# Self-attention: q and k turned as fp32 and split on leaving PSUM, with Q's turns between K's turn and P's

**Trace summary.** The page is one execution under the profiler, slowest core; times in us unless marked ns, Lnnn a source line. Parts: engine busy times, 40 slices in busy tenths (PEclk is TensorE's granted clock), DMA queues, the critical chain, the costliest instruction groups (busy, mean ns, idle before and its releaser), DMA issues. The chain is left out here.

```text
span 523.6 us, 9062 instructions; the slowest of 8 cores (516.2 to 523.6 us)
## 1 busy us (share of the span) xinstructions
PE 404.7 (77%) x3262; PEld 267.4 (51%) x3262; DVE 375.7 (72%) x753; ACT 291.9 (56%) x758; POOL 244.8 (47%) x243
## 2 busy tenths in 40 slices
PE   1477897879998899988986752786767756598994
PEld 0124464545655556555754521454534545477883
DVE  4568778877688876877577647789876996875442
ACT  3362587764678644777564025554665548646442
POOL 1073437742467334763315461754675465133442
PEclk9986999989999899999999885788988888999997
DMA  8706221202220020000000073110223051000000
GB/s 242 218 34 139 66 49 55 61 25 61 62 63 22 2 100 24 22 2 9 2 0 1 0 141 108 32 50 11 49 59 76 23 158 31 2 12 1 1 21 20
DMA packets 18972, 26.90 MB, mean 51 GB/s; under 512 B 2800, under 2 KB 13520, under 8 KB 18656
## 3 DMA queue, kind: packets, MB, share of 16 engines
q1 hardware_dynamic: 18928, 26.33, 18.7%
HBM read 24.52 MB, written 1.80 MB: 50 GB/s over the span
## 5 line engine op out<-in xcount | busy, mean ns | idle before, releaser
L830 PE MATMUL proj<-wkv_hl,c_hl 128*128 128x512 f16 x384 | 97.0, 397 | 10.9 <-DVE a_rot_q L795 3.5
L445 ACT ACTIVATE k_sq<-bridge 128x128 f16<-128x128 f32 x128 | 38.0, 300 | 52.4 <-DVE bridge L587 52.4
L830 PEld LDWEIGHTS proj<-wkv_hl,c_hl 128*128 128x128 f16 x384 | 37.3, 101 | 52.6 <-issue 14.9
L405 POOL TENSOR_TENSOR p_f<-p_f,p_scl 128x1028 f32<-128x1028 f32 x16 | 40.6, 2538 | 44.2 <-DVE p_scl L709 44.2
L1462 PE MATMUL a_proj<-a_wqkv,nT 128*128 128x512 f16 x126 | 36.6, 443 | 11.7 <-DVE nT L1415 9.4
L515 ACT ACTIVATE p_f<-s_n,s_min 128x257 f32<-128x257 f32 x64 | 32.0, 501 | 7.5 <-DVE s_min L686 7.5
L1842 POOL TENSOR_TENSOR m_h<-m_hf,m_h 128x512 f16<-128x512 f32 x18 | 21.9, 1214 | 27.4 <-ACT m_h L1864 27.4
L1160 POOL TENSOR_TENSOR a_s<-a_s,a_pscl 128x512 f32<-128x512 f32 x8 | 9.1, 1141 | 52.7 <-DVE a_pscl L1402 52.7
L374 POOL TENSOR_SCALAR k_ms<-k_ss 128x8 f32<-128x8 f32 x16 | 3.1, 196 | 63.7 <-ACT k_sq L445 63.6
L830 PE MATMUL proj<-wq_hl,nT 128*128 128x512 f16 x96 | 24.6, 408 | 10.3 <-DVE wq_hl L151 5.3
L880 PE MATMUL score<-kT,qT 128*128 128x257 f16 x192 | 26.9, 276 | 6.7 <-DVE s_min L686 6.4
(11 more groups left out here) (288 smaller groups left out, 1113.4 us busy)
## 6 DMA issues: line engine op xcount, KB each, us to landing
c_in<-in_ctx SPq DMA_DIRECT2D x16, 256.0 KB, 3.1
w_stage<-in_a_Wqkv SPq DMA_DIRECT2D x6, 512.0 KB, 5.0
w_stage<-in_Wo SPq DMA_DIRECT2D x4, 512.0 KB, 5.6
w_stage<-in_a_Wo SPq DMA_DIRECT2D x4, 512.0 KB, 8.0
a_v<-v_rows SPq DMA_DIRECT2D x32, 64.0 KB, 2.1
w_stage<-in_Wq SPq DMA_DIRECT2D x3, 512.0 KB, 7.8
biases<-in_bq SPq DMA_DIRECT2D x1, 1024.0 KB, 12.6
biases<-in_a_b SPq DMA_DIRECT2D x1, 1024.0 KB, 6.4
```

The source lines that it names most:

```text
L405: pool.tensor_tensor(p_f[:], p_f[:], p_scl[:].unsqueeze(2).broadcast_to([P, XKV, SE]), ALU.mult).then_inc(p_nd, 1)
L445: act.activation(k_sq[:, c, k * XD:(k + 1) * XD], k_b[:, c, k * XD:(k + 1) * XD], ACT.Square, accum_out=k_ss[:, c * XKV + k:c * XKV + k + ...
L830: ins = pe.matmul(out[0:a.shape[-1], 0:b.shape[-1]], a, b, start=(n == 0), stop=(n == len(terms) - 1))
```

**Old kernel.**

| | before |
|---|---|
| time, median of 3 runs | 525.89 us (524.62 to 551.39) |
| the profiled execution's own time | 525.3 us |
| its span, slowest core | 523.6 us |
| busy: TensorE, VectorE, ScalarE, GpSimd | 77%, 72%, 56%, 47% of the span |
| busy from 360 to 400 us (40 us, self-attention): TensorE, VectorE, ScalarE, GpSimd | 28.89, 33.54, 23.74, 22.33 us |
| start of the scores of three units in a row | 358.11, 373.81, 392.19 us |

**Computes.**

```python
q = (x @ Wq.T + bq).reshape(B, S, NUM_HEADS, HEAD_DIM).transpose(0, 2, 1, 3)
k = (x @ Wk.T + bk).reshape(B, S, NUM_KV, HEAD_DIM).transpose(0, 2, 1, 3)
v = (x @ Wv.T + bv).reshape(B, S, NUM_KV, HEAD_DIM).transpose(0, 2, 1, 3)
q, k = apply_rope(q), apply_rope(k)
qg = q.reshape(B, NUM_KV, GROUP, S, HEAD_DIM)
scores = jnp.einsum('bkgsd,bktd->bkgst', qg, k) * SCALE
scores = scores * key_weights.reshape(1, NUM_KV, GROUP, 1, 1)
scores = jnp.where(causal, scores, -jnp.inf)
a = jax.nn.softmax(scores, axis=-1)
o = jnp.einsum('bkgst,bktd->bkgsd', a, v)
return o.transpose(...).reshape(B, S, NUM_HEADS * HEAD_DIM) @ Wo.T + bo
```

**Patch.** Before, the rotated q and k were split in SBUF, and both fp16 parts were turned: K as 8 turns of 128x128, Q as 16 in two banks, copied out afterwards. Now the fp32 values are turned (K in 2 turns, Q0 and Q1 in 4 each), ScalarE writes the high part while it reads PSUM, and VectorE subtracts it from the same bank for the low part. The order of TensorE's turns was K, P0, P1, (M2), Q0, Q1; it is K, Q0, Q1, P0, P1, (M2). The scores go from 32 matmuls over 128 rows to 48 over 64 rows (three products of parts, two heads of a pair in the two halves of the rows). On VectorE the low parts of K, Q0 and Q1 stand behind the biases of M0 and M1 and in front of the weight pieces' low parts and of M2's bias; the statistics of the next tile's norm move from behind M2's bias to behind the scores' shift. Heads of Wq, of its bias and of the key weights are reordered by pairs on the way in.

```diff
         def order_t(t, i):
             out = ["K"] if has(t) else [None]
+            out += ["Q0", "Q1"] if has(t) else [None] * 2
             out += ["P0", "P1"] if has(t - 1) else [None] * 2
-            out += ["Q0", "Q1"] if has(t) else [None] * 2
...
-        turns = BankCount(order_t, units, 1, 2, emptier=lambda name: "dve" if name in ("Q0", "X", "FX") else "act")
+        turns = BankCount(order_t, units, 1, 2, emptier=lambda name: "dve" if name in ("K", "Q0", "Q1", "X", "FX") else "act")
+        as_f32 = lambda bank: bank[:].bitcast(F32)
...
# GpSimd
-                if has(t + 1):
-                    u = t + 1
-                    pool.wait_ge(q_hi, u + 1)
-                    pool.tensor_tensor(q_hl[u % 2][:, :, 1, :], flat(qk_c[u % 2][:, 0:UH]), q_hl[u % 2][:, :, 0, :], ALU.subtract).then_inc(q_lo, 1)
...
# ScalarE
-                    read_turned(t, "K", kT[u % 2][:].rearrange("p n k m -> p (n k m)"))
+                    act.wait_ge(t_fill, turns.filled(t, 0, "K"))
+                    act.activation(kT[u % 2][:, 0].rearrange("p k m -> p (k m)"), as_f32(bank_t[turns.bank(t, 0, "K")])[:, 0:UP * P],
+                                   ACT.Copy).then_inc(k_hi, 1)
+
+                if has(t):
+                    u = t
+                    for n in range(UP):
+                        act.wait_ge(t_fill, turns.filled(t, 0, f"Q{n}"))
+                        act.activation(qT[u % 2][:, 0, n], as_f32(bank_t[turns.bank(t, 0, f"Q{n}")]).rearrange("p (g b s) -> p b g s", g=AG, b=BT),
+                                       ACT.Copy).then_inc(q_hi, 1)
...
-                    act.activation(qT[u % 2][:, 2], src[:, 0], ACT.Copy)
-                    act.activation(qT[u % 2][:, 3], src[:, 1], ACT.Copy).then_inc(t_read_act, 1)
...
-                    for n in range(2):
-                        act.activation(k_hl[u % 2][:, :, 0, n, :], flat(qk_c[u % 2][:, UH:]), ACT.Copy).then_inc(k_hi, 1)
...
-                    act.activation(q_hl[u % 2][:, :, 0, :], flat(qk_c[u % 2][:, 0:UH]), ACT.Copy).then_inc(q_hi, 1)
...
# VectorE, behind the biases of M0 and M1
+                    dve.wait_ge(k_hi, u + 1)
+                    dve.tensor_tensor(kT[u % 2][:, 1].rearrange("p k m -> p (k m)"), as_f32(bank_t[turns.bank(t, 0, "K")])[:, 0:UP * P],
+                                      kT[u % 2][:, 0].rearrange("p k m -> p (k m)"), ALU.subtract).then_inc(t_read, 1)
+
+                if has(t):
+                    u = t
+                    for n in range(UP):
+                        dve.wait_ge(q_hi, UP * u + n + 1)
+                        dve.tensor_tensor(qT[u % 2][:, 1, n], as_f32(bank_t[turns.bank(t, 0, f"Q{n}")]).rearrange("p (g b s) -> p b g s", g=AG, b=BT),
+                                          qT[u % 2][:, 0, n], ALU.subtract).then_inc(t_read, 1)
...
                 for n in pieces.get(t - 1, ()):
                     stream.low(dve, n)
...
-                    dve.tensor_copy(qT[u % 2][:, 0], src[:, 0])
-                    dve.tensor_copy(qT[u % 2][:, 1], src[:, 1]).then_inc(t_read, 1)
...
-                    for n in range(2):
-                        ins = dve.tensor_tensor(k_hl[u % 2][:, :, 1, n, :], flat(qk_c[u % 2][:, UH:]), k_hl[u % 2][:, :, 0, 0, :], ALU.subtract)
-                    ins.then_inc(k_lo, 1)
...
# TensorE
+            def turn_f32(t, name, u, heads):
+
+                out = as_f32(bank_t[take(turns, t, name, T_READ)])
+                for n, h in enumerate(range(heads.start, heads.stop, 2)):
+                    ins = pe.transpose(out[:, n * P:(n + 1) * P], qk_c[u % 2][:, h:h + 2].rearrange("p h a f -> p (h a f)"), w["ident32"][:])
+                ins.then_inc(t_fill, 1)
...
-                    pe.wait_ge(k_lo, u + 1)
-                    turn(t, "K", [k_hl[u % 2][:, k, n].rearrange("p l d -> p (l d)") for n in range(2) for k in range(UK)])
+                    wait(pe, rot_done, u)
+                    turn_f32(t, "K", u, slice(UH, UH + UK))
+
+                if has(t):
+                    u = t
+                    for n in range(UP):
+                        turn_f32(t, f"Q{n}", u, slice(2 * AG * n, 2 * AG * (n + 1)))
...
-                    pe.wait_ge(q_lo, u + 1)
-                    for n in range(2):
-                        turn(t, f"Q{n}", [q_hl[u % 2][:, h].rearrange("p l d -> p (l d)") for h in range(8 * n, 8 * n + 8)])
...
-                    for k in range(UK):
-                        for b in range(BT):
-                            for n in range(2):
-                                ins = pe.matmul(bank_s[u % 2][:, k, b, :], qT[u % 2][:, k, b].rearrange("p g s -> p (g s)"),
-                                                kT[u % 2][:, n, k, b * S:(b + 1) * S], start=False, stop=(n == 1), skip_group_check=True)
+                    for b in range(BT):
+                        for kp in range(UP):
+                            for x, z in ((0, 0), (0, 1), (1, 0)):
+                                for e in range(2):
+                                    of = slice(e * AD, (e + 1) * AD)
+                                    ins = pe.matmul(bank_s[:, e, u % 2, kp * BT + b, :], qT[u % 2][of, x, kp, b].rearrange("p g s -> p (g s)"),
+                                                    kT[u % 2][of, z, kp, b * S:(b + 1) * S], start=False, stop=(x == 1), skip_group_check=True)
```

More of the change, by code:

```diff
@@ L1019, in self_attention @@
         bank_t, bank_m = ps("a_turn", [P, 1024], F16), ps("a_proj", [P, 512])
-        bank_s, bank_o = ps("a_score", [P, UK, BT, S]), ps("a_sum", [P, BT, AG * S])
+        bank_s = ctx.enter_context(nc.psum_tensor("a_score", [P, 2, 2, UP * BT, S], F32))
+        bank_o = ps("a_sum", [P, BT, AG * S])
         n_st, n_ag, n_r = sb("a_st", [P, 6]), sb("a_ag", [P, 2]), sb("a_r", [P, 2])
@@ L1025, in self_attention @@
                           for n, ap in zip(("a_qk1", "a_qkc1", "a_qks1"), bridged(w["bridge"])))
-        q_hl, k_hl = two("a_qhl", [P, UH, 2, AD], F16), two("a_khl", [P, UK, 2, 2, AD], F16)
         v_f = [w["b"][:, AQKV + n * UV:AQKV + (n + 1) * UV] for n in range(2)]
         v_hl, v4 = two("a_vhl", [P, 2, UV], F16), two("a_v4", [P, BT, UV], F16)
-        qT, kT = two("a_qT", [P, UK, BT, AG, S], F16), two("a_kT", [P, 2, UK, P], F16)
+        qT, kT = two("a_qT", [P, 2, UP, BT, AG, S], F16), two("a_kT", [P, 2, UP, P], F16)
         s_f = two("a_s", [P, UK * BT, S])
@@ L1038, in self_attention @@
         n_hi, k_hi, q_hi, v_hi, exp_done, p_hi, o_hi = (sem(n) for n in ("n_hi", "k_hi", "q_hi", "v_hi", "exp_done", "p_hi", "o_hi"))
-        n_rs, n_lo, k_lo, q_lo, c_done, p_nd, p_lo, p_lo2 = (sem(n) for n in ("n_rs", "n_lo", "k_lo", "q_lo", "c_done", "p_nd", "p_lo", "p_lo2"))
+        n_rs, n_lo, c_done, p_nd, p_lo, p_lo2 = (sem(n) for n in ("n_rs", "n_lo", "c_done", "p_nd", "p_lo", "p_lo2"))
         n_msd, n_xd, v_lo, rot_done, s_maxd, s_sub, p_invd = (sem(n) for n in ("n_msd", "n_xd", "v_lo", "rot_done", "s_maxd", "s_sub", "p_invd"))
@@ L1050, in self_attention @@
         flat = lambda ap: ap.rearrange("p h a f -> p h (a f)")
+        by_bank = lambda ap: ap.rearrange("p (e n) -> p e n", e=2)
         def order_t(t, i):
             out = ["K"] if has(t) else [None]
+            out += ["Q0", "Q1"] if has(t) else [None] * 2
             out += ["P0", "P1"] if has(t - 1) else [None] * 2
-            out += ["Q0", "Q1"] if has(t) else [None] * 2
             return out + (["X"] if later(t + 2) else ["FX"] if t == units - 1 else [None])
@@ L1142, in tile @@
                     u = t + 1
-                    wait(pool, q_lo, u - 1)
+                    if has(u - 2):
+                        pool.wait_ge(t_fill, turns.filled(u - 2, 0, "Q1"))
                     heads = slice(half(u) * UH, (half(u) + 1) * UH)
@@ L1240, in tile @@
                     act.activation(s_f[u % 2][:], s_f[u % 2][:], ACT.Exp).then_inc(exp_done, 1)
-                if has(t + 1):
-                    u = t + 1
-                    wait(act, rot_done, u)
-                    for n in range(2):
-                        act.activation(k_hl[u % 2][:, :, 0, n, :], flat(qk_c[u % 2][:, UH:]), ACT.Copy).then_inc(k_hi, 1)
-                if has(t + 1):
-                    u = t + 1
-                    wait(act, rot_done, u)
-                    act.activation(q_hl[u % 2][:, :, 0, :], flat(qk_c[u % 2][:, 0:UH]), ACT.Copy).then_inc(q_hi, 1)
                 if has(t):
@@ L1300, in tile @@
                         bias_out(t, c, q_cols[:, 512 * c:512 * (c + 1)], slice(0, 512)).then_inc(m_read, 1)
+                if has(t):
[9 more added lines that the diff above has]
+                                          qT[u % 2][:, 0, n], ALU.subtract).then_inc(t_read, 1)
+                if t == units - 1:
+                    half_stats(dve, sb_x, f, r)
+                    dve.wait_ge(f["rsd"], 1)
+                    half_shift(dve, sb_x, f, r)
                 for n in pieces.get(t - 1, ()):
@@ L1310, in tile @@
```

(55 more changed lines are left out.)

**After the run.** New time over old: 1.0126, so slower.

The changed kernel takes 532.26 us (median; 530.85 to 532.92) against 525.25 us before. The ratio is 1.0126, with a 95% interval from 1.0107 to 1.0145: slower by 1.3%, clear of the spread and short of 2%. The medians in this document count every execution, and a few of them were longer because one die ran at a lower clock; the ratios leave those out.

A forecast was written before the change was run, and what follows sets the result against it. A ring through all engines, about 16 to 18 us a turn, bounds the eight self-attention units. +0.3 us a unit (2 us in all) and weight pieces' +2 us twice give +6 us: 532 us, range 521 to 543.

The forecast's parts named there:

- the longer way: Per self-attention unit: K's and Q1's splits come before P's second turn, 3.3 us, so M2 starts 2.0 us later.
- its credits: Per unit, against the longer way: two qT copies gone (0.7 us), K's stalled rotations freed, about 1 us on average.
- the weight pieces: Their low parts, behind Q1's low part and before M2's bias, cost about +2 us each in first and second unit.
- The opposite case: Self-attention units: stalls vanish entirely, K's and Q0's turns hide under P's softmax; units 1.2 us shorter each, 517 us.

**Why the prediction's time was right and its sum was not.**

The forecast was 532 us, and 532.26 us was measured. The direction and the size held; the sum of terms behind them did not.

**The main cause was not in the sum.** The change also moves the statistics of the next tile's norm on VectorE from behind the bias of the third projection (M2) to behind the shift of the scores. GpSimd's small power for the norm waits for them, and in its fixed order the second product of Q's rotation stands behind that power. In the two units that have statistics GpSimd waited 14.9 us in all, and VectorE 6.1 us (twice 3.0, on each of the 8 cores) for that product at the sum of the rotation. With only the statistics put back the kernel took 526.37 us (ratio to before 1.0028); with only the statistics moved, in the kernel before, 533.79 us (ratio 1.0145). The prediction did not price this step at all, although the diff has it: 0.8 us of work, its place taken as free.

Measured against the kernel with the statistics put back, the stretches from one unit's row maximum to the next in which the two waits lie are 2.4 us longer each (20.49 against 18.12 and 20.35 against 18.00 us, medians of the cores). A third stretch is 1.7 us longer (17.50 against 15.82), in which TensorE had a granted clock of 0.50 for 3 us; why it had is open. What the prediction had summed to 6 us, the longer way, its credits and the weight pieces, is all still in the kernel with the statistics put back, and comes to 0.28% there, about 1.5 us.

**The longer way to P's second turn: right.** The step said that this turn would start 2.0 us later in each unit, since K's and Q1's splits must first clear the two banks. Measured in one unit: 2.97 us after P's last copy against 1.27, that is 1.7 us later; with the statistics put back it is 1.7 to 2.4 us later in the turns from the third on (medians of the cores). In the changed kernel one turn, whose first projections ran at the lower clock, has 3.4 us. The four fp32 turns took 0.66 us instead of the 1.24 estimated; the hand-overs between the engines, not priced, add 0.2 us together.

**What stands against it: right in size, not in its reason.** The step gave 0.7 us for the two copies that go and about 1 us for K's rotations that GpSimd stalled, as GpSimd would be done earlier without Q's split. The groups of this operation from 300 to 452 us, first in the kernel before (core 1), then in the changed one (core 5), then in the one with the statistics put back and Q's turns behind M2 (core 4): count, busy us, mean ns, idle before:

```profile
L1325 DVE TENSOR_TENSOR a_qks<-a_qk,a_rot 128x128 f32<-128x128 f32 x8 | 8.4, 1086 | 0.1
...
L1325 DVE TENSOR_TENSOR bridge<-bridge,a_rot 128x128 f32<-128x128 f32 x6 | 3.1, 554 | 0.0
```

```profile
L1326 DVE TENSOR_TENSOR a_qks<-a_qk,a_rot 128x128 f32<-128x128 f32 x8 | 2.3, 330 | 0.1
...
L1326 DVE TENSOR_TENSOR bridge<-bridge,a_rot 128x128 f32<-128x128 f32 x6 | 1.5, 289 | 0.1
```

```profile
L1328 DVE TENSOR_TENSOR a_qks<-a_qk,a_rot 128x128 f32<-128x128 f32 x8 | 7.4, 964 | 0.1
...
L1328 DVE TENSOR_TENSOR bridge<-bridge,a_rot 128x128 f32<-128x128 f32 x6 | 3.6, 637 | 0.0
```

They fall from 11.5 to 3.8 us in 7 units, 1.1 us a unit. The third kernel has lost Q's split on GpSimd just as well, and its rotations take 11.0 us. So the lost split does not free them by itself. What differs there is that P's second turn, and with it M2's bias and K's rotation, comes about 2 us earlier: the rotation started at 387.94 in one unit, beside a product of GpSimd that ran from 388.19 to 390.59. With Q's turns in front of P's and the statistics put back, that product ended at 390.28 and the rotation started at 391.24. The longer way itself brings K's rotation behind the product. The Trainium skill, "SBUF — State Buffer", section "Who interferes with whom", states that a VectorE instruction with two inputs in SBUF contends with a GpSimd instruction that reads SBUF, and that the order of issue decides which of the two blocks. The trace agrees that they contend: in the kernel before, the same pair of operations took 2.04 us from 389.09 on, beside GpSimd's product that had started at 388.44, and it took 0.49 us in the changed one where GpSimd was idle.

So the way lengthened by 1.7 us was paid for by 0.7 + 1.1 us, of which the 0.7 us was not measured by itself. Two kernels show that the net is small: with the statistics back in place, Q's turns in front of P's gave 526.37 us (ratio to before 1.0028, 1.0001 to 1.0056) and behind M2 526.58 us (1.0006, 0.9990 to 1.0022). The balance differs by unit: from the last but one row maximum to the last, where there is no projection and no rotation to gain from, it is 16.24 us after and 14.60 before.

**The weight pieces: wrong.** The step said that the pairs of pieces, now behind Q1's low part, cost about 2 us in the first unit and 2 us in the second. From the stage's first statistics to the first row maximum the time became 0.3 us shorter (18.83 against 19.09). In this unit the pair took 2.35 us, not 3.10, beside M2, which had itself moved behind Q1's turn. From the first row maximum to the second the time became 0.4 us longer (18.36 against 17.97), though 0.8 us of statistics had left this stretch; with them put back it is 19.56 us, 1.6 us longer than before. The pair is not what made it so: it held up M2's bias by 0.3 us, and by 0.4 us before the change. In this unit the longer way to P's second turn has little to be paid with, as K's rotation took 0.49 us before, too. This step, 4 of the 6 us forecast, failed, and stood by chance in the place of the 6.1 us that had been overlooked.

**The opposite case** asked for stalls that vanish and for K's and Q0's turns hidden under P's softmax. The stalls went. The turns did not come early: in one unit of the changed kernel they started at 369.89, behind the second projection (M1), 0.5 us before P's last copy ended. And K's high part stands behind that copy in ScalarE's order (370.37 after 370.36), so the chain could begin no earlier.

**What to carry to other kernels.**

Moving an instruction on one engine moves the wait of whoever uses its result, and with it all that stands behind that wait in the other engine's fixed order. Before moving a small producer, look up its consumer in the other engine's order and read what is queued behind: here 0.8 us of statistics held a 2.3 us product, and 6.1 us of VectorE with it. A sum that comes out at the measured time is not yet an explanation: each term has to be found again in the trace after.

**What the runs showed of the hardware that was not expected.**

A wait can shield another engine. With the power moved out of its way, GpSimd's product ran beside VectorE's weight pieces, and both took longer: the pair from 2.42 to 4.58 us, the product from 2.34 to 3.33 us. Of the pair the first piece took 1.30 us and the second 3.37, where the two took 1.21 and 1.29 us without the product. That fits with taking turns: the product's added 1 us is what was left of the first piece, and the second piece ended 1.1 us after the product (340.49 and 339.41). The power itself took 1.75 us beside the sum of the rotation, and 0.55 us without it. This goes with the fact that taking away both waits won back only part of the loss (529.22 us); the stretch with this collision was 1.3 us longer than with the statistics put back.

A long unit may also make a later one longer through TensorE's clock. Two stretches of the changed kernel (span, busy us and instructions of TensorE, its weight loads, VectorE, ScalarE and GpSimd, granted clock, DMA share, GB/s) and the first two projections in them, then the same projections with the statistics put back:

```profile
403.00:410.00 7.00, 5.76 (x22) 2.68 (x22) 3.23 (x7) 2.94 (x6) 3.41 (x4) 0.76 0.45 91
404.50:407.50 3.00, 3.00 (x9) 1.08 (x8) 0.69 (x1) 1.28 (x3) 1.15 (x1) 0.50 0.27 69
```

```profile
403.46 4.45 PE L1459 MATMUL a_proj<-a_wqkv,nT 128*128 128x512 f16 x12 [2.42 <-DVE nT L1412]
```

```profile
398.94 2.76 PE L1459 MATMUL a_proj<-a_wqkv,nT 128*128 128x512 f16 x12 [2.41 <-DVE nT L1412]
```

The twelve matmuls took 4.45 us, for 3 us of it at a granted clock of 0.50, the lower of the two levels (1.2 of 2.4 GHz). In the other kernel they took 2.76 us at 1.00, though TensorE had idled just as long right before (2.4 us). Behind this the interval 4 - 5 is 17.50 us with the statistics moved and 15.82 us with them put back (medians of the cores). In the changed kernel the unit before had TensorE busy for 1.70 of the 7 us from 382 to 389. But both kernels have a stretch at the lower level one unit earlier (0.50 from 387.3 to 389.8 in the changed one, where six matmuls of the projection took 2.74 us, and 0.57 from 388.6 to 391 in the other, where six took 2.50); only the changed one has a second. And with the statistics moved in the kernel before, the interval 4 - 5 did not grow (17.35 us, as before). What lowered the clock was not tried by itself, so that it follows from the wait for GpSimd is not shown.
